# Gated cross-attention: the streaming loads move from ScalarE's queue to SyncE's, and one product of three steps moves ahead of attend

## The chip, the core and the metric

One core of a Trainium2 chip runs the kernel. The metric is the time of one execution in microseconds (us), the median of several runs. The core's engines are TensorE (PE: matrix products), VectorE (DVE), ScalarE (ACT), GpSimd (POOL) and SyncE (SP), which here only issues DMAs; ScalarE issues some too. Each engine works through its own list of instructions in order, and they wait for each other by semaphores.

## The reference

For 32 batches of 112 query rows (512 wide) and 375 memory rows (256 wide), all in float32:

```python
memory_proj = einsum('bme,de->bmd', memory, W_mem)
scores = einsum('bnd,bmd->bnm', hidden, memory_proj) / sqrt(512)
attn = softmax(scores)
memory_context = einsum('bnm,bmd->bnd', attn, memory_proj)
gate = sigmoid(einsum('bnf,df->bnd', concat([hidden, memory_context]), W_gate) + b_gate)
fused = hidden + gate * memory_context
out = fused * rsqrt(mean(fused ** 2) + 1e-6) * norm_w
```

## The kernel before

The kernel never builds memory_proj. It takes q = x W_mem (256 wide), scores q against memory itself, and turns attn times memory (called am, 112 x 256) into the context by a product with W_mem, and into its share of the gate by a product with a matrix wga made once. Every operand of a product is split in a high and a low part, and each product is three: high by high, high by low, low by high. ScalarE makes the high parts (`high`, L570), VectorE or GpSimd the low ones (`low`, L766 and L977).

Batches come in groups of 8; the 896 rows of a group are 7 tiles of 128 rows for the gate, the context and the output. A loop of steps, written out on every engine, does in **step s** (I number the steps by this s):

- TensorE: `score(s)`; the pieces of q for a coming stretch of batches (in steps that are 2, 3, 6 or 7 within their group; two pieces in 2 and 3, where `both` is true); `gate_x`, the gate's product over x for a coming tile, 12 products; `attend(s - 1)`, which makes am(s - 1); then for the tile of this step `gate_am` (the gate's product over am) and `context`. In the steps where `both` is true `gate_x` stands behind `attend`, in the others ahead of it.
- VectorE finds the row maximum (`maximum`), and ScalarE takes exponentials(s). The result is transposed in 32 x 32 blocks by VectorE (`turn_p`) and moved to its place by four DMAs of SyncE (`move_p`, called **p(s)** in the text, into pT_raw); ScalarE's `pT_high` and VectorE's `pT_low` split it for `attend(s)` of the next step. ScalarE's `pT_high(s - 1)` stands ahead of exponentials(s), and VectorE's `pT_low(s - 1)` behind `turn_p(s)`.
- am(s - 1) goes the same way: ScalarE (L618), `turn_am`, four DMAs (`move_am`, **am(s - 1)** in the text, into amT_raw), `amT_high` and `amT_low` in the next step, and then `gate_am`.
- SyncE: `move_p(s)`, `move_am(s - 1)`, and `finish` of the tile of the step before, which loads one x tile for later (L283) and stores one output tile (L290). Steps 3, 11, 19 and 27 have no `finish`.
- ScalarE issues, right behind exponentials(s), `load_mems(s + 2)`, a load of 760 KB that holds a batch's memory in two layouts, and in steps 2, 4 and 6 of a group (there are 8 in the loop) `load_xT`, 672 KB or 448 KB of the next group's x transposed. Three buffers hold mems, so load n waits until GpSimd has made the low parts of batch n - 3:

```python
act.wait_ge(memT_lo_ready, n - RAW + 1)
act.wait_ge(mem_lo_ready, n - RAW + 1)
act.dma_start(raws[n % RAW], mems_d[n]).then_inc(mems_loaded[n % RAW], 16)
```

DMAs that SyncE issues go through one hardware queue (q1), ScalarE's through another (q10).

Of the kernel before, what the change touches and what calls it, by code (L numbers as in the profile page):

```python
# [13 lines left out]
BATCHES, ROWS, D = 32, 112, 512  # L14
# [8 lines left out]
DC, EC = D // P, E // P  # L23
# [5 lines left out]
RAW = 3  # L29
UNITS = [(0, 336), (336, 336), (672, 224)]  # L30
N_UNITS = len(UNITS)
# [24 lines left out]
def tile_at(step):  # L56

    group, of = divmod(step - TILE_LAG, GROUP)
    return TILES * group + of if 0 <= group < GROUPS and of < TILES else None
# [7 lines left out]
def x_half_at(step):  # L67

    group, of = divmod(step - TILE_LAG, GROUP)
    return TILES * group + of + 2 if of > 0 else None  # L70
# [24 lines left out]
def x_load_at(step):  # L95

    group, of = divmod(step, GROUP)
    if of in (2, 4, 6) and group + 1 < GROUPS:
        return group + 1, of // 2 - 1
    return None  # L100


def build_gated_cross_attention(nc, x_d, xT_d, mems_d, first_d, wmT_d, wgT_d, b_d, nw_d, out_d):
    ctx = ExitStack()
    with ctx:
        def sb(name, shape, dt=F32):
            return ctx.enter_context(nc.sbuf_tensor(name, shape, dt))
# [4 lines left out]
        def sem(name):  # L112
            return ctx.enter_context(nc.semaphore(name))
# [10 lines left out]
        xT_raw = sb("xT_raw", [P, DC * COLS])  # L124
# [31 lines left out]
        raws = [mems_raw[:, 0], mems_raw[:, 1], first_raw[:]]  # L156
# [67 lines left out]
        xT_loaded = [sem(f"xT_loaded{i}") for i in range(N_UNITS)]  # L224
        memT_loaded = [sem(f"memT_loaded{i}") for i in range(RAW)]
        mems_loaded = [sem(f"mems_loaded{i}") for i in range(RAW)]
        x_loaded = [sem(f"x_loaded{i}") for i in range(X_SLOTS)]
        y_stored = [sem(f"y_stored{i}") for i in range(2)]
        xT_hi_ready, xT_lo_ready = sem("xT_hi_ready"), sem("xT_lo_ready")
        memT_hi_ready, memT_lo_ready = sem("memT_hi_ready"), sem("memT_lo_ready")  # L230
        mem_hi_ready, mem_lo_ready = sem("mem_hi_ready"), sem("mem_lo_ready")
# [17 lines left out]
        def _(sp):  # L249
            def load_xT(g, unit):  # L250
                c, n = UNITS[unit]
                if g > 1 or (g == 1 and unit > 0):
                    sp.wait_ge(xT_lo_ready, N_UNITS * (g - 1) + unit + 1)
                sp.dma_start(xT_raw[:, DC * c:DC * (c + n)],
                             xT_d[g, :, DC * c:DC * (c + n)]).then_inc(xT_loaded[unit], 16)
# [19 lines left out]
            def move_am(n):  # L275
                sp.wait_ge(blocks_am_ready, n + 1)
                if n >= 2:
                    sp.wait_ge(amT_lo_ready, n - 1)
                for q in range(Q):
                    sp.dma_start(amT_flat[n % 2][:, q], blocks_am_rows[n % 2][q]).then_inc(am_turned[n % 2], 16)  # L280

            def load_x(tile):
                sp.dma_start(x_rows[:, tile % X_SLOTS], x_d[tile]).then_inc(x_loaded[tile % X_SLOTS], 16)  # L283
# [10 lines left out]
            c, n = UNITS[1]  # L294
# [30 lines left out]
            load_x(0)  # L325
            load_x(1)
            load_xT(1, 0)
            load_x(2)
            load_x(3)

            for s in range(OPENING, ENDING):
                move_p(s)
                move_am(s - 1)
                if tile_at(s - 1) is not None:
                    finish(tile_at(s - 1))
            n = ENDING
# [18 lines left out]
        def _(pe):  # L355
# [67 lines left out]
            def gate_x(t, kinds=slice(0, 3)):  # L423
                if t == 1:
                    pe.wait_ge(wga_lo_ready, 1)
                if t >= 3:
                    pe.wait_ge(z_ready, t - 2)
                c = t % TILES * P
                for left, right in ((xT_hi, wgx_hi), (xT_hi, wgx_lo), (xT_lo, wgx_hi))[kinds]:
                    for i in range(DC):  # L430
                        mm = pe.matmul(gate_ps[t % 3][:], left[:, i, c:c + P], right[:, i],  # L431
                                       start=left is xT_hi and right is wgx_hi and i == 0, stop=False)
                if kinds.stop == 3:
                    mm.then_inc(gate_x_done, 1)
# [94 lines left out]
            for s in range(OPENING, ENDING):  # L529
                t = tile_at(s)  # L530
                both = len(q_pieces_at(s)) == EC
                score(s)
                if both:
                    for g, unit, half in q_pieces_at(s):
                        q_piece(g, unit, half)
                if x_half_at(s) is not None and not both:
                    gate_x(x_half_at(s))
                attend(s - 1)
                if x_half_at(s) is not None and both:
                    gate_x(x_half_at(s))  # L540
                if not both:
                    for g, unit, half in q_pieces_at(s):
                        q_piece(g, unit, half)
                if t is not None:
                    gate_am(t)
                    context(t)

            n = ENDING
# [19 lines left out]
        def _(act):  # L568
# [63 lines left out]
                act.wait_ge(z_ready, t + 1 + i)  # L632
                act.activation(z[:, t % 2, cols], z[:, t % 2, cols], ACT.Tanh, scale=0.5).then_inc(tanh_ready, 1)  # L633

            def load_mems(n):
                act.wait_ge(memT_lo_ready, n - RAW + 1)
                act.wait_ge(mem_lo_ready, n - RAW + 1)
                act.dma_start(raws[n % RAW], mems_d[n]).then_inc(mems_loaded[n % RAW], 16)

            def load_xT(g, unit):  # L640
                c, n = UNITS[unit]
                act.wait_ge(xT_lo_ready, N_UNITS * (g - 1) + unit + 1)
                act.dma_start(xT_raw[:, DC * c:DC * (c + n)],
                              xT_d[g, :, DC * c:DC * (c + n)]).then_inc(xT_loaded[unit], 16)

            half = DC // 2
            c, n = UNITS[0]
            act.wait_ge(first_loaded, 16)
# [21 lines left out]
            c, n = UNITS[1]  # L670
# [36 lines left out]
            for s in range(OPENING, ENDING):  # L707
                t, before = tile_at(s), tile_at(s - 1)
                pT_high(s - 1)
                exponentials(s)  # L710
                if s + 2 < BATCHES:
                    load_mems(s + 2)
                if x_load_at(s) is not None:
                    load_xT(*x_load_at(s))
                if before is not None:
                    square(before)
                amT_high(s - 2)
                split_memT(s + 1)
                if len(q_pieces_at(s)) == EC:
                    for g, unit, half in q_pieces_at(s):  # L720
                        q_high(g, unit, half)
                    split_mem(s)
                    attended(s - 1)
                else:
                    attended(s - 1)
                    split_mem(s)
                    for g, unit, half in q_pieces_at(s):
                        q_high(g, unit, half)
                if x_unit_at(s) is not None:
                    split_xT(*x_unit_at(s))  # L730
                if t is not None:
                    tanh(t)

            n = ENDING
# [356 lines left out]
```

## Time and profile before

| | |
|---|---|
| median of 3 runs | 300.57 us (298.49 to 303.77) |
| profiled execution, its own time | 300.57 us |
| its span on the core | 298.7 us |
| TensorE busy | 277.9 us (93%) |
| VectorE, ScalarE, GpSimd busy | 187.6, 172.9, 190.6 us |
| DMA: moved, mean rate | 61.41 MB, 206 GB/s |
| share of the DMA engines' time, q1 and q10 | 41.3% and 24.5% |

The span is what the profile covers; the execution's time has 1.87 us more around it. A busy TensorE is not one at its peak, as its products are pipelined and their ends are modelled. The page cuts the span in 40 slices of some 7.5 us each.

### The profile page before, as it was taken

What the parts mean: (1) busy time and instruction counts of PE and PEld (TensorE: products, weight loads), DVE (VectorE), ACT (ScalarE), POOL (GpSimd) and SP (SyncE); (2) the same over time, 40 slices, a digit from 0 to 9 for tenths busy, and PEclk for the clock granted to TensorE, in tenths of its full rate; (3) what the DMA queues carried; (4) which work ended last, traced back from release to release, by engine and by line L of the source; (5) the groups of instructions that cost most, each with busy time, mean ns of one, the idle gap of its engine ahead of it and who ended that gap; (6) DMA issues with size and microseconds to landing.
All of it is one profiled execution on the core that took longest, in us unless ns stands there. A gap on an engine that the chain in (4) does not pass through costs nothing.

```text
span 298.7 us, 4880 instructions
## 1 busy us (share of the span) xinstructions
PE 277.9 (93%) x1479; PEld 239.8 (80%) x1479; DVE 187.6 (63%) x356; ACT 172.9 (58%) x363; POOL 190.6 (64%) x257
## 2 busy tenths in 40 slices
PE   8999949999999999999999999789999999999681
PEld 4977938879888998779888988678988998887561
DVE  4995726765566736775666735566666646666465
ACT  4875644754757744754667744745666745665332
POOL 1094715976796944976796945697496955697102
PEclk9999968999999999999999999999999999999998
DMA  7959596757676685848676686558756656663422
GB/s 276 423 191 317 150 286 201 250 162 255 206 206 219 183 307 141 277 126 260 212 206 218 171 257 202 170 204 275 215 157 175 206 162 203 170 205 99 119 81 77
DMA packets 52873, 61.41 MB, mean 206 GB/s; under 512 B 38640, under 2 KB 38896, under 8 KB 52592
## 3 DMA queue, kind: packets, MB, share of 16 engines
q1 hardware_dynamic: 47808, 35.27, 41.3%
q10 hardware_dynamic: 5040, 25.83, 24.5%
q8 instruction: 12, 0.20, 0.3%
q14 instruction: 13, 0.11, 0.1%
HBM read 43.25 MB, written 7.34 MB: 169 GB/s over the span
## 4 chain that ended last, share of the span: by engine, by line
PE 64%; POOL 9%; DVE 7%; DMA 7%; SPq 5%; ACT 4%; issue 2%; DVEq 0%; ACTq 0%; POOLq 0%
PE gate_ps L431 18%; POOL xT_lo L977 4%; DMA pT_raw<-blocks_p 4%; PE ctx_ps L359 3%; PE ctx_ps L361 3%; PE ctx_ps L366 3%; PE gate_ps L359 3%; PE gate_ps L361 3%; DMA amT_raw<-blocks_am 3%; PE gate_ps L366 3%; PE q_ps L366 3%; PE q_ps L359 3%; PE q_ps L361 3%; PE score_ps L366 3%; SPq L273 3%; PE score_ps L359 3%
## 5 line engine op out<-in xcount | busy, mean ns | idle before, releaser
L977 POOL TENSOR_TENSOR memT_lo<-mems_raw,memT_hi 128x376 fp32r<-128x376 f32 x42 | 42.0, 1019 | 34.7 <-ACT memT_hi L570 34.7
L977 POOL TENSOR_TENSOR mem_lo<-mems_raw,mem_hi 128x256 fp32r<-128x256 f32 x66 | 48.4, 760 | 4.6 <-ACT mem_hi L570 4.0
L1002 POOL TENSOR_TENSOR guarded<-meansq,eps 128x1 f32<-128x1 f32 x27 | 9.2, 342 | 56.1 <-ACT work L628 56.0
L633 ACT ACTIVATE work<-work 128x512 f32<-128x512 f32 (+1 forms) x29 | 17.7, 615 | 26.4 <-DVE work L808 26.1
L603 ACT ACTIVATE probs<-score_ps,shift 112x375 f32<-112x375 f32 x32 | 18.3, 571 | 25.2 <-DVE shift L779 25.2
L570 ACT ACTIVATE wgc_hi<-pT_raw 128x384 fp32r<-128x384 f32 x32 | 16.6, 519 | 25.2 <-DMA pT_raw<-blocks_p 25.2
L815 DVE SCALAR_TENSOR_TENSOR ctx_ps<-work,ctx_ps 128x512 f32<-128x512 f32 x26 | 18.1, 696 | 19.8 <-ACT work L633 15.6
L977 POOL TENSOR_TENSOR xT_lo<-xT_raw,xT_hi 128x336 fp32r<-128x336 f32 (+1 forms) x36 | 30.0, 862 | 0.3
L431 PE MATMUL gate_ps<-wgx_hi,xT_hi 128*128 128x512 f32 x108 | 29.2, 392 | 0.0
L431 PE MATMUL gate_ps<-wgx_lo,xT_hi 128*128 128x512 f32 x108 | 29.0, 391 | 0.0
L431 PE MATMUL gate_ps<-wgx_hi,xT_lo 128*128 128x512 f32 x108 | 28.9, 389 | 0.0
L779 DVE TENSOR_REDUCE shift<-score_ps 112x1 f32<-112x375 f32 x32 | 17.5, 547 | 14.9 <-PE score_ps L366 14.6
L618 ACT ACTIVATE am<-am_bank,share 112x256 f32<-112x256 f32 x32 | 15.1, 472 | 19.4 <-issue 16.7
L832 DVE SCALAR_TENSOR_TENSOR work<-ctx_ps,rstd,norm_w 128x512 f32<-128x512 f32 x26 | 19.5, 750 | 10.6 <-POOL rstd L1004 10.5
L808 DVE TENSOR_TENSOR work<-gate_ps,b_gate 128x512 f32<-128x512 f32 (+1 forms) x29 | 19.3, 667 | 10.7 <-PE gate_ps L366 10.7
L785 DVE STREAM_TRANSPOSE blocks_p<-probs 128x384 f32<-128x384 f32 x32 | 18.4, 576 | 9.5 <-ACT probs L603 6.7
L359 PE MATMUL gate_ps<-wga_hi,amT_hi 128*128 128x512 f32 x56 | 18.4, 410 | 6.2 <-ACT amT_hi L570 6.1
L431 PEld LDWEIGHTS gate_ps<-wgx_lo,xT_hi 128*128 128x128 f32 x108 | 20.3, 188 | 4.5
L977 POOL TENSOR_TENSOR memT_lo<-first_raw,memT_hi 128x376 fp32r<-128x376 f32 x20 | 20.7, 1056 | 4.7 <-ACT memT_hi L570 4.7
L431 PEld LDWEIGHTS gate_ps<-wgx_hi,xT_lo 128*128 128x128 f32 x108 | 20.2, 188 | 4.2
L977 POOL TENSOR_TENSOR mem_lo<-first_raw,mem_hi 128x256 fp32r<-128x256 f32 x30 | 23.2, 802 | 0.4
L766 DVE TENSOR_TENSOR wgc_hi<-pT_raw,wgc_hi 128x384 fp32r<-128x384 f32 x32 | 20.0, 623 | 4.7 <-ACT wgc_hi L570 4.7
(143 smaller groups left out, 701.7 us busy)
## 6 DMA issues: line engine op xcount, KB each, us to landing
mems_raw<-in_mems ACTq DMA_DIRECT2D x18, 760.0 KB, 5.0
x_rows<-in_x SPq DMA_DIRECT2D x28, 256.0 KB, 3.4
out<-work SPq DMA_DIRECT2D x27, 256.0 KB, 3.4
first_raw<-in_mems ACTq DMA_DIRECT2D x9, 760.0 KB, 4.9
pT_raw<-blocks_p SPq DMA_DIRECT2D x128, 48.0 KB, 3.3
amT_raw<-blocks_am SPq DMA_DIRECT2D x128, 32.0 KB, 2.1
xT_raw<-in_xT ACTq DMA_DIRECT2D x5, 672.0 KB, 6.4
mems_raw<-in_mems SPq DMA_DIRECT2D x2, 760.0 KB, 5.2
```

Source lines behind the costliest of these rows:

```text
L359: pe.matmul(out, l_hi, r_hi, start=first and i == 0, stop=False)
L361: pe.matmul(out, l_hi, r_lo, start=False, stop=False)
L366: mm = pe.matmul(out, l_lo, r_hi, start=False, stop=last and i == len(lefts) - 1)
L431: mm = pe.matmul(gate_ps[t % 3][:], left[:, i, c:c + P], right[:, i], start=left is xT_hi and right is wgx_hi and i == 0, stop=False)
L603: act.activation(probs[0:ROWS, 0:KEYS], scores[:, 0:KEYS], ACT.Exp, bias=shift[:, n % 2:n % 2 + 1], accum_out=total[:, n % 2:n % 2 + 1]).t ...
L633: act.activation(z[:, t % 2, cols], z[:, t % 2, cols], ACT.Tanh, scale=0.5).then_inc(tanh_ready, 1)
L766: return dve.tensor_tensor(out, in_, high.bitcast(F32), ALU.subtract)
L785: dve.transpose(turned_p[n % 2], probs_blocks).then_inc(blocks_p_ready, 1)
L808: dve.tensor_tensor(z[:, t % 2, cols], gate_ps[t % 3][:, cols], b_gate[:, cols], ALU.add).then_inc(z_ready, 1)
L815: dve.scalar_tensor_tensor(out=bank[:, cols], in0=z[:, t % 2, cols], scalar=1.0, in1=bank[:, cols], op0=ALU.add, op1=ALU.mult).then_inc(u_ ...
L832: dve.scalar_tensor_tensor(out=y[:, t % 2, cols], in0=bank[:, cols], scalar=rstd[:, t % 2:t % 2 + 1], in1=norm_w[:, cols], op0=ALU.mult, o ...
L977: return pool.tensor_tensor(out, in_, high.bitcast(F32), ALU.subtract)
```

## The change

Two things are edited. First, ScalarE's `load_mems` and `load_xT` are removed with their two calls in its loop, and SyncE issues these loads: one, load_mems(5), ahead of the loop, between the first x rows, and then in each step s load_mems(s + 3) and the step's load_xT, behind `move_am(s - 1)` and ahead of `finish`. The load that ScalarE would have issued in step s + 1 is thus in SyncE's step s; that of xT stays in step s. Each keeps its waits. Second, `gate_x` stands ahead of `attend` in the steps with `both` too. Of those, steps 10, 18 and 26 have a `gate_x`.

```diff
@@ SyncE
             load_x(1)
             load_xT(1, 0)
+            load_mems(5)
             load_x(2)
             load_x(3)
 
             for s in range(OPENING, ENDING):
                 move_p(s)
                 move_am(s - 1)
+                if s + RAW < BATCHES:
+                    load_mems(s + RAW)
+                if x_load_at(s) is not None:
+                    load_xT(*x_load_at(s))
                 if tile_at(s - 1) is not None:
                     finish(tile_at(s - 1))
@@ TensorE
                 if both:
                     for g, unit, half in q_pieces_at(s):
                         q_piece(g, unit, half)
-                if x_half_at(s) is not None and not both:
+                if x_half_at(s) is not None:
                     gate_x(x_half_at(s))
                 attend(s - 1)
-                if x_half_at(s) is not None and both:
-                    gate_x(x_half_at(s))
@@ ScalarE
                 pT_high(s - 1)
                 exponentials(s)
-                if s + 2 < BATCHES:
-                    load_mems(s + 2)
-                if x_load_at(s) is not None:
-                    load_xT(*x_load_at(s))
                 if before is not None:
                     square(before)
```

SyncE's list before, from p(18) on; x4 are the four pieces of p or am:

```order
L273 DMA pT_raw<-blocks_p 128x1x96 x4
L280 DMA amT_raw<-blocks_am 128x1x64 x4
L283 DMA x_rows<-in_x 128x512
L290 DMA out<-work 128x512
L273 DMA pT_raw<-blocks_p 128x1x96 x4
L280 DMA amT_raw<-blocks_am 128x1x64 x4
```

SyncE's list now, from p(18) to the load of step 19 (mems_raw and first_raw are the three buffers of mems):

```order
L273 DMA pT_raw<-blocks_p 128x1x96 x4
L280 DMA amT_raw<-blocks_am 128x1x64 x4
L266 DMA mems_raw<-in_mems 128x1520
L254 DMA xT_raw<-in_xT 128x1344
L283 DMA x_rows<-in_x 128x512
L290 DMA out<-work 128x512
L273 DMA pT_raw<-blocks_p 128x1x96 x4
L280 DMA amT_raw<-blocks_am 128x1x64 x4
L266 DMA mems_raw<-in_mems 128x1520
```

Between am(17) and p(19) there were an x row and a store, and now there are four issues; am(18) has a load behind it too.

TensorE's list before, from the last products of step 18's q pieces to the score of step 19 (am_bank is attend's bank, wgc_hi holds the split p):

```order
L366 MATMUL q_ps1<-xT_hi,wm_lo 128x336 x4
L359 MATMUL am_bank<-mem_hi,wgc_hi 112x256 x3
L361 MATMUL am_bank<-mem_lo,wgc_hi 112x256 x3
L366 MATMUL am_bank<-mem_hi,wgc_hi 112x256 x3
L431 MATMUL gate_ps1<-wgx_hi,xT_hi 128x512 x4
L431 MATMUL gate_ps1<-wgx_lo,xT_hi 128x512 x4
L431 MATMUL gate_ps1<-wgx_hi,xT_lo 128x512 x4
L359 MATMUL score_ps<-memT_hi,qT_hi 112x376 x2
```

TensorE's list now, the same place:

```order
L371 MATMUL q_ps1<-xT_hi,wm_lo 128x336 x4
L436 MATMUL gate_ps1<-wgx_hi,xT_hi 128x512 x4
L436 MATMUL gate_ps1<-wgx_lo,xT_hi 128x512 x4
L436 MATMUL gate_ps1<-wgx_hi,xT_lo 128x512 x4
L364 MATMUL am_bank<-mem_hi,wgc_hi 112x256 x3
L366 MATMUL am_bank<-mem_lo,wgc_hi 112x256 x3
L371 MATMUL am_bank<-mem_hi,wgc_hi 112x256 x3
L364 MATMUL score_ps<-memT_hi,qT_hi 112x376 x2
```

The twelve products of `gate_x` have gone from behind attend(17) to ahead of it; the same is so in steps 10 and 26, and no other product has moved.

## Rows read from the trace of the kernel before

**Rows 1.** The page, 40 slices of the span: TensorE's granted clock in tenths.

```profile
PEclk9999968999999999999999999999999999999998
```

**Rows 2.** Waits, whole span: engine line waited for: us in total, times, longest.

```profile
PE gate_ps L359 <- ACT amT_hi L570: 6.1, 4, 3.1
```

**Rows 3.** Timeline, steps 3 to 5: start us, us, engine line op out<-in [idle before <-releaser].

```profile
37.22 0.38 ACTq L638 DMA_DIRECT2D first_raw<-in_mems  x1
...
42.69 1.19 PE L359 MATMUL gate_ps<-wga_hi,amT_hi 128*128 128x512 f32 x2 [3.10 <-ACT amT_hi L570]
...
47.48 0.50 PE L359 MATMUL score_ps<-memT_hi,qT_hi 128*112 128x376 f32 x2
...
55.09 0.50 PE L359 MATMUL score_ps<-memT_hi,qT_hi 128*112 128x376 f32 x2
```

**Rows 4.** Busy time by stretch: us, busy (x count) per engine, PEclk, DMA share, GB/s.

```profile
43.00:45.00 2.00, 2.00 (x6) 1.52 (x6) 0.81 (x4) 1.85 (x5) 1.66 (x2) 0.50 0.89 312
```

**Rows 5.** Timeline of TensorE, the first score product of steps 11, 13, 27, 29.

```profile
105.99 0.51 PE L359 MATMUL score_ps<-memT_hi,qT_hi 128*112 128x376 f32 x2
...
121.77 0.57 PE L359 MATMUL score_ps<-memT_hi,qT_hi 128*112 128x376 f32 x2
...
243.05 0.51 PE L359 MATMUL score_ps<-memT_hi,qT_hi 128*112 128x376 f32 x2
...
258.18 0.50 PE L359 MATMUL score_ps<-memT_hi,qT_hi 128*112 128x376 f32 x2
```

**Rows 6.** Timeline, steps 18 to 21: SyncE's issues, TensorE's products, waits for landings.

```profile
165.96 1.87 SPq L283 DMA_DIRECT2D x_rows<-in_x  x1
...
170.74 1.07 PE L431 MATMUL gate_ps<-wgx_hi,xT_hi 128*128 128x512 f32 x4
...
172.06 2.48 SPq L280 DMA_DIRECT2D amT_raw<-blocks_am  x4
...
173.46 0.51 PE L359 MATMUL score_ps<-memT_hi,qT_hi 128*112 128x376 f32 x2
...
176.10 0.53 ACT L570 ACTIVATE wgc_hi<-pT_raw 128x384 fp32r<-128x384 f32 x1 [4.55 <-DMA pT_raw<-blocks_p]
...
178.34 0.61 PE L366 MATMUL am_bank<-mem_hi,wgc_hi 128*112 128x256 f32 x3 [0.33 <-DVE wgc_hi L766]
...
188.55 0.71 PE L359 MATMUL gate_ps<-wga_hi,amT_hi 128*128 128x512 f32 x2 [1.99 <-ACT amT_hi L570]
...
191.45 0.57 PE L359 MATMUL score_ps<-memT_hi,qT_hi 128*112 128x376 f32 x2
```

**Rows 7.** Timeline, steps 16 and 17, which are ordinary ones.

```profile
155.81 2.49 SPq L280 DMA_DIRECT2D amT_raw<-blocks_am  x4
...
156.11 2.14 POOL L977 TENSOR_TENSOR mem_lo<-mems_raw,mem_hi 128x256 fp32r<-128x256 f32 x3
...
157.36 0.50 PE L359 MATMUL score_ps<-memT_hi,qT_hi 128*112 128x376 f32 x2
...
158.34 0.59 SPq L283 DMA_DIRECT2D x_rows<-in_x  x1
...
158.98 0.43 SPq L290 DMA_DIRECT2D out<-work  x1
...
159.23 0.33 ACTq L638 DMA_DIRECT2D mems_raw<-in_mems  x1
...
160.47 2.49 SPq L273 DMA_DIRECT2D pT_raw<-blocks_p  x4
```

**Rows 8.** Timeline, opening: a burst of loads by SyncE, and the landing behind it.

```profile
20.91 0.60 SPq L314 DMA_DIRECT2D work<-in_wmT  x1
...
28.69 0.52 ACT L570 ACTIVATE wgc_hi<-pT_raw 128x384 fp32r<-128x384 f32 x1 [2.31 <-DMA pT_raw<-blocks_p]
```

**Rows 9.** Chain that ended last, within 33 to 58 us: start us, us, what.

```profile
38.04 4.07 DMA amT_raw<-blocks_am
```

**Rows 10.** DMA issues from 30.3 to 33.6 us: count, KB each, median us to landing.

```profile
pT_raw<-blocks_p SPq DMA_DIRECT2D x4, 48.0 KB, 2.0
```

More of the change, by code:

```diff
@@ L633, in tanh @@
                 act.activation(z[:, t % 2, cols], z[:, t % 2, cols], ACT.Tanh, scale=0.5).then_inc(tanh_ready, 1)
[L635 to L644, printed above, removed]
             half = DC // 2
```

## The prediction

> **What bounds the kernel now.** I read the page's slices first: TensorE's granted clock is full nearly everywhere [rows 1], and the view of waits then shows how little this engine waits; the largest item is its own first gate product over the attended rows waiting for ScalarE's amT_hi, 6.1 us in four places [rows 2]. So TensorE's program order sets the time, and a change can only win where it stands or lose by making it stand. Next I read the timeline by steps, from one score to the next. An ordinary step takes 7.61 us (47.48 to 55.09) [rows 3] and holds no gap. The reader is to see three exceptions: step 3, which ends at 47.48, holds a stand of 3.10 us and runs on at half the clock (1.2 GHz) [rows 3, 4]; steps 11 and 12 with 15.78 us (105.99 to 121.77), steps 19 and 20 with 17.99 us (173.46 to 191.45), and steps 27 and 28 with 15.13 us (243.05 to 258.18) [rows 5, 6]. The last pair has no stall, so the same work costs 15.13 us, and the three pairs carry 0.65, 2.86 and 0 us of stall.
>
> **ScalarE's issues go.** 27 loads of mems and 8 of xT leave ScalarE's queue. They cost it an issue of 0.38 us each (the one at 37.22) [rows 3], but TensorE waits for ScalarE only where ScalarE itself waits for a landing [rows 2, 6]. An ordinary step has room for the issues beside its 7.61 us. I take 0, bounds 0 and -0.3 (one issue in a step that is late anyway).
>
> **SyncE gets them.** Its ordinary step holds p 2.49, am 2.49, x row 0.59 and store 0.43 [rows 7], 6.0 us. A load by this queue took 0.60 us (the one at 20.91, the nearest row of a large load on this queue) [rows 8]. With one load 6.6, with two 7.2 us, of 7.61. By time: am ends at 158.30, GpSimd has finished mem_lo(s) at 158.25, so the new wait is over as the queue comes to it; load, x row and store would end at 158.30 + 0.6 + 0.6 + 0.45 = 160.0, and p is due at 160.47 [rows 7]. Behind the waiting load stand the x row, the store and the next p; ScalarE and then attend wait for that p. Cost 0 in the 18 of 26 steps that have no xT load, with a cover of 0.5 us. Where a step has an xT load as well, p would start about 0.1 us late; p has more than that to spare, as ScalarE's copy of it stands ahead of exponentials, which wait for the score of their own step anyway, and attend stands behind a score and a gate product. 0 again; if the issue stretched to the 1.87 us that an x row took beside two large loads [rows 6], the cover would be gone (rival two).
>
> **Loads behind am instead of beside it.** At 37.22 ScalarE hands in a load while SyncE is at am(1); its last piece, issued at 38.04, takes 4.07 us [rows 3, 9]. Pieces followed 0.7 us later by a load on the same queue took 2.0 us [rows 10]. Now no large load is handed in until am is. The Trainium skill (DMA: Bandwidth & Descriptors, Queues, rings and completion order) says that a DMA engine takes turns between the rings of different queues and consumes each ring in order; rows 9 and 10 agree with that. The same page's rules for kernel authors say that spreading DMAs over issuing engines saves only sequencer time, by which moving them back would cost those issues and nothing else: the sum would then be the three pairs' move of the gate product alone, three times the 0.9 worked out below, +2.7 us, in place of the sum below.
>
> *Step 3.* am(1) lands at 38.04 + 2.0 = 40.0, the gate product starts 0.58 us after that (42.11 to 42.69) [rows 3, 9], at 40.6 in place of 42.69: 2.1 us sooner. But p(3) is next. It is handed in behind four x rows, xT(1,0) and now load 5 as well: from 38.69 on 2,456 KB. A burst on this queue alone (512, 384 and 760 KB, then four pieces) ran from 20.91 to 28.69, 7.8 us [rows 8]; the other 800 KB at the 312 GB/s of 43 to 45 us [rows 4] add 2.6. So p(3) lands at 49.1, and the second half of attend(3) starts 2.24 us behind a landing (176.10 to 178.34) [rows 6], at 51.35. Then some 0.35 us, and gate and context, 2.90 us (188.55 to 191.45) [rows 6]: step 5 starts at 54.6 against 55.09, -0.5. TensorE, that came early, stands for some 3 us ahead of it. It stood 3.10 us before 42.69 and then ran at 0.50, so that 2.9 us of products took 4.79 (42.69 to 47.48) [rows 3, 4]: the price of that, 0 to 1.9, I take in the middle, 1.0, since the stand now falls in two parts. **Step 3: +0.5**, bounds -3.2 (p(3) lands by 46.4, two microseconds behind its last issue, no fall of the clock) and +2.7.
>
> **The gate product ahead of attend** (steps 10, 18, 26). A gate product of x takes 2.72 us (170.74 to 173.46) [rows 6], and attend(17) ends that much later, at 173.46 instead of 170.74, so am(17) is handed in at 174.8 instead of 172.06 [rows 6]. Step 18 itself is as long as before. am(17) lands at 174.8 + 1.9 (to its last piece) + 2.0 = 178.7, the gate product over it, in step 19, can start at 179.3; its place is 0.35 us behind the row at 178.34, less the 0.33 that this one waited, 178.4. **+0.9** in each of the three pairs, bounds +0.5 (its wait hidden in part behind attend's own) and +2.0 (if the load right behind the pieces hurts them as at 38.04).
>
> **What this pushes on SyncE.** am(17) is done at 177.3; then come load, xT load, x row and store until 179.4, and only then p(19), which is due at 176.6 (3.1 us into step 19; 157.36 to 160.47) [rows 7]. These 1,944 KB stand ahead of it in one ring: 7.8 us + 288 KB at 312 GB/s, 0.9, gives 8.7 [rows 4, 8], bounds 7.8 and the 10.1 us that the same bytes took over both queues (165.96 to 176.10) [rows 6]; I take 8.7, as its row is of one queue, which this is now. p(19) lands at 177.3 + 8.7 = 186.0. Attend(19) has its second half at 188.2, and with gate and context step 21 starts at 188.2 + 0.35 + 2.9 = 191.5, bounds 190.6 and 192.9. Its place without this would be 173.46 + 15.13 + 0.9 = 189.5. So steps 19 and 20 take 18.0 us with the change. In steps 11 and 12, now 15.78, **+2.2**; in steps 19 and 20, now 17.99, **0**: there am(18)'s late landing, the 1.99 us before 188.55 [rows 6], goes, and p(19)'s takes its place. Steps 27 and 28 have no xT load; p(27) is handed in from 5.3 us into the step on, behind 1,272 KB, and lands by 10.3; step 28 starts at 8.4, and the second half of its attend stands 4.5 us further in (score 1.0, gate product 2.7, first half 0.7), so it needs that landing, with 2.24 us on top, by 12.9 only. What counts is the late am: **+0.9**.
>
> The moved xT load also makes another p late in each group (that of steps 3, 5, 7 instead of 2, 4, 6). Step 7 is long and hides it; step 5's p, handed in about 3.1 us into its step, lands some 6 us after that, and attend needs it, by the reckoning above, 4.5 - 2.24 = 2.3 us into a step that starts 7.61 us or more after the last. 0, bounds 0 and +0.7 for each of three.
>
> **Sum.** 0.5 + 2.2 + 0 + 0.9 = +3.6 on a span of 298.7 us, 302.3; the profiled execution took 300.57, which is 1.87 more than its span, and is the median of the three runs too. **304.2 us**, or 1.2% slower. The gain of the change is taken by what stands next in line each time, a large burst ahead of p.
>
> **Rivals.**
> *One, it becomes faster.* The single ring drains at its better end: p(3) lands by 46.4 and p(19) by 185.1. Then step 3 gives -3.2, steps 11 and 12 +1.3, 19 and 20 -0.9, 27 and 28 +0.5: -2.3, **298.3 us**. For it: the loads start 0.9 us sooner in an ordinary step (158.30 against 159.23) [rows 7]. Against: 1,944 KB handed in within 2 us.
> *Two, SyncE becomes the bound.* Issues of this queue stretch when large loads are pending: 1.87 us at 165.96 against 0.59 at 158.34 [rows 6, 7]. SyncE's step reaches 7.61 us when a load's issue takes 1.6 us. If each took the 1.87, some 22 steps would grow by 0.3 us: +6.6 on the forecast, **310.8 us**. Against: that row is one among many ordinary ones.
> *Three, nothing comes of it.* The am pieces that are no longer hurt pay for the moved product, and p(19) is not late: the pairs then take 15.13 + 0.9 = 16.0 us, so +0.3, -2.0 and +0.9, with step 3's +0.5 a sum of -0.3: **300.3 us**. It wants p(19) to land by 184.2.
>
> **How the numbers follow.** Forecast 0.50 (302 to 307), rival one 0.24, two 0.13, three 0.13. The range reaches from a little under rival one's centre nearly to rival two's: 297.5 to 309. Two per cent, about what a measurement of this kernel can tell from no change (its runs went from 298.49 to 303.77), is 294.6 and 306.6: faster 0.05, being rival one with the bounds of step 3 exceeded; slower 0.18, rival two and the upper bounds of the pairs; the same 0.77.
>
> **What would show it.** Right: am(1)'s last piece lands within 2.1 us and the stall of 3.10 us is near 1; a new stall of 2 to 3 us before attend(3); gate product of step 11, 19 and 27 about 0.9 us late on amT_hi; steps 11 and 12 near 18 us; ScalarE's longest waits for pT landings at steps 12 and 20; ordinary steps at 7.61. Wrong: ordinary steps longer (SyncE), pT landing within 7 us of the first load ahead of it, or a pair shorter than 15.8 us. The prediction fails on the high side if the single ring makes every p late, and on the low side if the clock stays full in step 4.

## The result, and the profile of the changed kernel

| | before | changed |
|---|---|---|
| median of 3 runs | 300.57 us (298.49 to 303.77) | 316.81 us (314.52 to 317.41) |
| ratio, 95% interval | | 1.0559 (1.0411 to 1.0709) |
| profiled execution, its span | 300.57, 298.7 us | 317.96, 316.1 us |
| mean granted clock of TensorE | 0.984 | 0.958 |

The change makes the kernel 5.6% slower; 304.2 us was forecast, with a range up to 309. The profiled execution of the changed kernel is the slowest of its four and had a lower clock than the other three (0.958 against 0.968 to 0.975), so the ratio leaves it out, and the account by steps below has a difference a little larger than the ratio. In the page's slices the one dip of the clock before [rows 1] has become three, and one more in the ending:

```profile
PEclk9999996899999999699999999599999999999798
```

The view of waits: engine, line, releaser, us in total, times, longest. The item of [rows 2] has shrunk from 6.1 to 4.2 us and has no long part left. The item that stood second before has grown past it: the first half of attend waits for the split p, 14.4 us in place of 3.3 (the first line is from before).

```profile
PE am_bank L359 <- ACT wgc_hi L570: 3.3, 3, 2.4
...
PE am_bank L364 <- ACT wgc_hi L573: 14.4, 6, 5.0
PE gate_ps L364 <- ACT amT_hi L573: 4.2, 6, 1.0
```

Timeline, steps 3 and 4 (start, length, instruction, idle before it and its releaser), to be read beside [rows 3]: step 3 now ends at 44.46, and its stand is 0.98 in place of 3.10 us. Step 4 holds a new one of 5.02 us, and ends at 59.39, 14.93 us long.

```profile
41.58 0.70 PE L364 MATMUL gate_ps<-wga_hi,amT_hi 128*128 128x512 f32 x2 [0.98 <-ACT amT_hi L573]
...
44.46 0.57 PE L364 MATMUL score_ps<-memT_hi,qT_hi 128*112 128x376 f32 x2
...
52.93 0.52 ACT L573 ACTIVATE wgc_hi<-pT_raw 128x384 fp32r<-128x384 f32 x1 [7.46 <-DMA pT_raw<-blocks_p]
...
53.50 0.98 PE L364 MATMUL am_bank<-mem_hi,wgc_hi 128*112 128x256 f32 x3 [5.02 <-ACT wgc_hi L573]
...
59.39 0.50 PE L364 MATMUL score_ps<-memT_hi,qT_hi 128*112 128x376 f32 x2
```

Timeline, steps 19 to 21, beside [rows 6]: SyncE hands in mems, xT, an x row and a store within 1.5 us, then p(19) at 188.82. ScalarE waits 5.08 us for its landing, TensorE stands 2.64 us, and its products behind the stand take longer: 1.05 us a pair of the gate's where the same pair took 0.70 at 188.31.

```profile
182.69 0.50 PE L364 MATMUL score_ps<-memT_hi,qT_hi 128*112 128x376 f32 x2
...
186.50 0.54 SPq L266 DMA_DIRECT2D mems_raw<-in_mems  x1
...
187.08 0.43 SPq L254 DMA_DIRECT2D xT_raw<-in_xT  x1
...
188.31 0.70 PE L364 MATMUL gate_ps<-wga_hi,amT_hi 128*128 128x512 f32 x2 [0.72 <-ACT amT_hi L573]
...
188.82 2.82 SPq L273 DMA_DIRECT2D pT_raw<-blocks_p  x4
...
197.27 0.52 ACT L573 ACTIVATE wgc_hi<-pT_raw 128x384 fp32r<-128x384 f32 x1 [5.08 <-DMA pT_raw<-blocks_p]
...
197.85 0.98 PE L364 MATMUL am_bank<-mem_hi,wgc_hi 128*112 128x256 f32 x3 [2.64 <-ACT wgc_hi L573]
...
200.30 1.05 PE L364 MATMUL gate_ps<-wga_hi,amT_hi 128*128 128x512 f32 x2
...
204.82 0.51 PE L364 MATMUL score_ps<-memT_hi,qT_hi 128*112 128x376 f32 x2
```

Timeline of TensorE, steps 11 to 13 and the scores of steps 27 and 29, beside [rows 5]:

```profile
109.81 0.50 PE L364 MATMUL score_ps<-memT_hi,qT_hi 128*112 128x376 f32 x2
...
124.74 0.61 PE L364 MATMUL am_bank<-mem_hi,wgc_hi 128*112 128x256 f32 x3 [2.40 <-ACT wgc_hi L573]
...
132.30 0.57 PE L364 MATMUL score_ps<-memT_hi,qT_hi 128*112 128x376 f32 x2
...
255.16 0.50 PE L364 MATMUL score_ps<-memT_hi,qT_hi 128*112 128x376 f32 x2
...
272.05 0.50 PE L364 MATMUL score_ps<-memT_hi,qT_hi 128*112 128x376 f32 x2
```

Busy time by stretch, in step 12 behind its stand (columns as in [rows 4]): the granted clock is half.

```profile
128.00:130.00 2.00, 2.00 (x6) 1.57 (x5) 0.42 (x1) 1.89 (x2) 2.00 (x4) 0.50 0.34 72
```

The account, from score to score of the two profiled executions:

| steps | before | changed | difference | forecast |
|---|---|---|---|---|
| 3 and 4 | 21.93 | 25.22 | +3.3 | +0.5 |
| 5 | 8.22 | 7.70 | -0.5 | 0 |
| 11 and 12, then 13 | 15.78, 9.01 | 22.49, 7.66 | +6.7, -1.35 | +2.2, 0 |
| 19 and 20, then 21 | 17.99, 8.99 | 22.13, 7.61 | +4.1, -1.4 | 0, 0 |
| 27 and 28 | 15.13 | 16.89 | +1.8 | +0.9 |
| 30 | 3.81 | 5.08 | +1.3 | 0 |
| score of 31 to the end | 29.09 | 31.36 | +2.3 | 0 |
| 2 | 8.25 | 9.19 | +0.9 | 0 |
| ordinary steps | 7.61 | 7.61 | 0 | 0 |

I do not put the ending's 2.3 and step 2's 0.9 us down to the change. Step 2 lies ahead of it and took 8.6 to 9.6 us in all but one of the kernels below; and from the score of step 31 the ending took 29.0 to 31.3 us in them, whatever their edit, mostly by whether the clock fell behind a stand of 1.7 to 2.6 us that all of them have there (30.6 us or more where it fell, 30.1 or less where it did not; it fell in the changed kernel and not in the kernel before).

### The profile page after: what moved, and what is told of

It is laid out like the page before. It is cut to its first block and busy times, and to the rows that moved or that the text cites. A ratio compares the mean times of both kernels' runs of the same rounds, so it can differ in the third digit from the quotient of the medians.

```text
span 316.1 us, 4880 instructions
## 1 busy us (share of the span) xinstructions
PE 285.9 (90%) x1479; PEld 245.2 (78%) x1479; DVE 184.1 (58%) x356; ACT 171.9 (54%) x363; POOL 191.3 (61%) x257
## 5 line engine op out<-in xcount | busy, mean ns | idle before, releaser
L990 POOL TENSOR_TENSOR guarded<-meansq,eps 128x1 f32<-128x1 f32 x27 | 12.0, 444 | 70.8 <-ACT work L631 70.8
L364 PE MATMUL am_bank<-mem_hi,wgc_hi 128*112 128x256 f32 x96 | 17.8, 296 | 14.4 <-ACT wgc_hi L573 14.4
L436 PE MATMUL gate_ps<-wgx_hi,xT_lo 128*128 128x512 f32 x108 | 29.7, 398 | 0.0
L364 PEld LDWEIGHTS am_bank<-mem_hi,wgc_hi 128*112 128x112 f32 x96 | 14.8, 183 | 18.8 <-ACT wgc_hi L573 16.9
L965 POOL TENSOR_TENSOR xT_lo<-xT_raw,xT_hi 128x336 fp32r<-128x336 f32 (+1 forms) x36 | 28.9, 836 | 0.2
L787 DVE STREAM_TRANSPOSE blocks_am<-am 128x256 f32<-128x256 f32 x32 | 14.2, 444 | 20.5 <-ACT am L621 20.2
```

Of the source, the lines that this page charges most:

```text
L364: pe.matmul(out, l_hi, r_hi, start=first and i == 0, stop=False)
L787: dve.transpose(turned_am[n % 2], am_blocks).then_inc(blocks_am_ready, 1)
L965: return pool.tensor_tensor(out, in_, high.bitcast(F32), ALU.subtract)
```

## The experiments

Runs with the same number in the column "before" were made together and share their runs of the kernel before, so the ratio is what compares. The last column names what the run bears on.

| run | median us | before | ratio (95%) | |
|---|---|---|---|---|
| e1 queue alone | 306.69 | 302.06 | 1.0174 (1.0093 to 1.0255) | opening |
| e2 gate product alone | 314.55 | 302.06 | 1.0435 (1.0380 to 1.0490) | am beside a load |
| e3 stands filled | 313.48 | 302.06 | 1.0411 (1.0340 to 1.0482) | the clock's part |
| e4 xT with ScalarE | 311.31 | 302.06 | 1.0309 (1.0226 to 1.0391) | burst shorter |
| e5 e2, four loads behind am | 305.36 | 301.48 | 1.0190 (1.0131 to 1.0249) | e2's cause |
| e6 opening mended | 310.75 | 301.48 | 1.0347 (1.0256 to 1.0439) | step 4 |
| e7 xT a step later | 311.16 | 301.48 | 1.0372 (1.0290 to 1.0454) | steps 12, 20 |
| e8 before, opening mended | 301.16 | 301.48 | 1.0047 (0.9998 to 1.0096) | no gain |
| e9 changed, mended | 306.12 | 299.92 | 1.0221 (1.0151 to 1.0291) | the product's part |
| e10 e9 without the product | 299.47 | 299.92 | 0.9983 (0.9946 to 1.0020) | the queue's part |
| e11 e8 with fills | 300.22 | 299.92 | 1.0000 (0.9958 to 1.0042) | no gain |
| e12 e10, reordered again | 301.97 | 302.26 | 1.0029 (0.9977 to 1.0080) | the stand moves on |

**Each edit alone.** e1 is the changed kernel with the product back behind attend, e2 the kernel before with only this:

```diff
-                if x_half_at(s) is not None and not both:
+                if x_half_at(s) is not None:
                     gate_x(x_half_at(s))
                 attend(s - 1)
-                if x_half_at(s) is not None and both:
-                    gate_x(x_half_at(s))
```

> The loads stand in SyncE's queue as in the changed kernel, and gate_x of steps 10, 18 and 26 is back behind attend. Theory N (p lands late behind the burst in one ring, TensorE stands before the second half of attend, and its granted clock halves behind the stand): am(9) and am(17) are handed in 2.7 us sooner, so the bursts start sooner and p(11) and p(19) land 2.7 us sooner against TensorE; the stands of 2.4 and 2.64 us in steps 12 and 20 shrink to under 1 us, and the clock stays full there. Step 4 and the ending keep their losses (3.3 and 3.5 us together with step 3). About 307 us (305 to 309). Theory M (the single queue costs time wherever it is used, the place of the gate product is nothing): 313 us or more. Theory G (the moved product alone is the loss): 301 us.

> The kernel before, with gate_x of steps 10, 18 and 26 ahead of attend and all loads still issued by ScalarE. Theory N: the gate product over am of steps 11, 19 and 27 comes some 0.9 us late in each pair, and p(11) and p(19) stay behind the same loads as before, as these are issued by ScalarE at its own time: 302 to 304 us. Theory G: 314 us or more. If the two edits simply add, this and the run with the queue alone give +16 us together; if they act together, less.

e1 came out as theory N has it: the stands of steps 12 and 20 are 0.61 and 0.72 us, steps 11 and 12 take 16.96 us, the clock stays full there, and step 4 keeps a stand of 3.29 us with half the clock. e2 missed by 11 us: the product alone costs 12.5 us, nearly what theory G has. Its waits and its timeline in step 19:

```profile
PE gate_ps L359 <- ACT amT_hi L568: 15.2, 7, 3.3
```

```profile
179.15 2.49 SPq L280 DMA_DIRECT2D amT_raw<-blocks_am  x4
...
180.62 0.34 ACTq L636 DMA_DIRECT2D mems_raw<-in_mems  x1
...
185.99 0.42 ACT L568 ACTIVATE amT_hi<-amT_raw 128x256 fp32r<-128x256 f32 x1 [4.47 <-DMA amT_raw<-blocks_am]
...
186.55 0.71 PE L359 MATMUL gate_ps<-wga_hi,amT_hi 128*128 128x512 f32 x2 [3.26 <-ACT amT_hi L568]
```

am(17), 2.7 us later than it was, is handed in from 179.15 to 181.64, and ScalarE's load falls in its midst. It is the meeting of [rows 9] again, at a place where there had been none: a small transfer's pieces and a large load of the other queue, handed in at the same time. The stands are 2.67, 3.26, 2.74 and 2.40 us in steps 11, 19, 27 and 28. The changed kernel does not have them (0.72 at 188.31), as its loads cannot go ahead of am. So e1's 4.6 and e2's 12.5 us add up to about the whole by chance: what e2 loses is not what the changed kernel loses.

**e5: the meeting taken away.** In e2, loads 13, 21, 29 and 30 are handed in by SyncE behind am:

```diff
+BEHIND_AM = (13, 21, 29, 30)
...
                 move_am(s - 1)
+                if s + RAW in BEHIND_AM:
+                    load_mems(s + RAW)
...
-                if s + 2 < BATCHES:
+                if s + 2 < BATCHES and s + 2 not in BEHIND_AM:
```

> The kernel before with gate_x ahead of attend, as in the run with the gate alone (314.6 us), but the loads of batches 13, 21, 29 and 30 are handed in by SyncE behind am(9), am(17), am(25) and am(26) in place of ScalarE's a step later. In that run TensorE stood 2.67, 3.26, 2.74 and 2.40 us for amT_hi in steps 11, 19, 27 and 28, and each time ScalarE's load of 760 KB had been handed in between the pieces of am, whose last ones then took 4.7 us in place of 1.9. Theory C (the move of the product costs by this meeting alone): the four stands fall to under 1 us, 303 to 306 us. Rival L (am is late because attend ends 2.7 us later, whatever else is moved): the stands stay, 312 to 315 us.

305.4 us, within the 303 to 306 of theory C, and rival L is out. In step 19 the load now follows am, and the stand is 0.70:

```profile
177.15 2.48 SPq L281 DMA_DIRECT2D amT_raw<-blocks_am  x4
...
179.73 0.54 SPq L267 DMA_DIRECT2D mems_raw<-in_mems  x1
...
181.52 0.70 PE L362 MATMUL gate_ps<-wga_hi,amT_hi 128*128 128x512 f32 x2 [0.70 <-ACT amT_hi L571]
```

**e3: what the half clock costs.** In the changed kernel, in steps 4, 12 and 20, ahead of attend, 18, 10 and 10 times

```diff
+                    pe.matmul(q_ps[0][:], wm_hi[:, 0, 0:P], wgx_hi[:, 0], start=True, stop=True)
```

> The changed kernel, with 18, 10 and 10 extra products ahead of attend in steps 4, 12 and 20, which fill TensorE's stands there; they write a bank that nobody reads at that time, and nothing of the computation is left out. If part of the loss is the halved clock behind the stands (1.2, 2.9 and 2.3 us by the products' durations at either clock), the three dips of the granted clock go and the time is about 310 us (309 to 312). If the clock costs nothing beside the wait, the stands just get filled, and the time stays at 316.8 us or grows by what the extra products stick out, up to 2 us.

```profile
193.53 2.43 PE L486 MATMUL q_ps<-wgx_hi,wm_hi 128*128 128x512 f32 x10
...
195.79 0.52 PE L365 MATMUL am_bank<-mem_hi,wgc_hi 128*112 128x256 f32 x3
...
199.84 0.51 PE L365 MATMUL score_ps<-memT_hi,qT_hi 128*112 128x376 f32 x2
```

The timeline of step 20 shows the ten products where the stand was. With TensorE at work there the clock stays full in steps 4, 12 and 20, and the ratio falls from 1.056 to 1.041, some 4.5 us; the two intervals touch, so that size is rough. Steps 11 and 12 take 20.12 in place of 22.49 us, steps 19 and 20 take 19.34 in place of 22.13; but steps 13 and 21 take 8.65 and 8.66 us, 1.0 more each, and in step 3, which was not filled, the clock fell this time, for 1.5 us. So the half clock is some 4.5 of the 16 us, less than the 6.4 of the expectation, since a part of what it takes is waited for otherwise. The forecast of 310 us was 3.5 too low, by that and by the kernel before, which was 1.5 us slower in these runs than in the first ones.

**e4 and e7: less ahead of p(11) and p(19).** e4 leaves the loop's xT loads with ScalarE; e7 keeps them in SyncE's queue, a step later:

```diff
-                if x_load_at(s) is not None:
-                    load_xT(*x_load_at(s))
+                if s > OPENING and x_load_at(s - 1) is not None:
+                    load_xT(*x_load_at(s - 1))
```

> The changed kernel, but the eight loads of xT in the loop are ScalarE's again, behind its exponentials, as before; the loads of mems stay with SyncE. Theory N: 672 KB less stand ahead of p(11) and p(19) in their ring, yet the same bytes still move at that time over the other ring. If order in the ring counts, they land some 2 us sooner and the stands of 2.4 and 2.64 us go, with them the clock's fall: 307 us (305 to 310). If only the bytes count, whichever ring they are in, p lands as late as in the changed kernel: 315 to 317 us.

> The changed kernel with each xT load of the loop one step later (steps 3, 5 and 7 of a group in place of 2, 4 and 6), so that 1,272 KB stand ahead of p(11) and p(19) in place of 1,944 KB. Theory N (bytes ahead in the ring): p(11) and p(19) land 7.1 to 7.7 us after the first load in place of 8.8, the stands of 2.4 and 2.6 us in steps 12 and 20 fall to about 1 us, and the clock stays full or nearly so: 307 to 311 us. If something else than the bytes ahead makes p late (the moved product alone), the stands stay: 315 to 318 us.

Both take the long stands away from steps 12 and 20 and leave the clock full there. e7's steps 20 and 21 (step 20 is 8.64 us long, against 13.63 in the changed kernel):

```profile
187.75 0.57 PE L364 MATMUL score_ps<-memT_hi,qT_hi 128*112 128x376 f32 x2
...
193.17 0.60 PE L371 MATMUL am_bank<-mem_hi,wgc_hi 128*112 128x256 f32 x3 [0.69 <-DVE wgc_hi L754]
...
196.39 0.50 PE L364 MATMUL score_ps<-memT_hi,qT_hi 128*112 128x376 f32 x2
...
202.46 0.61 PE L371 MATMUL am_bank<-mem_hi,wgc_hi 128*112 128x256 f32 x3 [1.43 <-DVE wgc_hi L754]
```

So what stood ahead of p was the cause: with 1,272 KB in place of 1,944 KB ahead of them, p(11) and p(19) land 7.6 and 7.9 us after the first load in place of 10.5 and 10.8. Part of it comes back at once: the xT load is now ahead of p(20), and step 21 is 9.30 us in place of 7.61. e4 has stands of 0.55 us at most in steps 12 and 20 too. It does not tell the ring from the time, though, as its expectation meant it to: ScalarE hands in its xT loads at 174.81 and 192.97, 12 us ahead of p(19) and 6 us behind it, so these bytes do not move beside p(19) at all.

```profile
174.81 0.33 ACTq L639 DMA_DIRECT2D xT_raw<-in_xT  x1
...
186.90 2.76 SPq L273 DMA_DIRECT2D pT_raw<-blocks_p  x4
```

That the ring alone is what counts is therefore not shown. [Rows 6] speak against it: before, the same 1,944 KB over both rings made p(18) land 10.1 us after the first of them. e4's time lies between its two forecasts, nearer to the first, as its opening took 26.4 us for steps 3 and 4.

**e6 and e8: the opening.** In e6, p(3) goes ahead of load 5, and three of the large loads behind am(2), as below; besides, load 31 is ScalarE's again. e8 has the same order of the opening in the kernel before, with load 5 handed in by SyncE.

```diff
             load_x(0)
-            load_x(1)
-            load_xT(1, 0)
+            move_p(3)
             load_mems(5)
-            load_x(2)
-            load_x(3)
+            load_x(1)
...
                 move_am(s - 1)
+                if s == OPENING:
+                    load_x(2)
+                    load_xT(1, 0)
+                    load_x(3)
```

> The changed kernel with p(3) handed in ahead of load 5 and behind one x row, the other x rows and xT(1,0) behind p(3) or am(2), and load 31 given back to ScalarE. Theory N (the burst of 2,456 KB ahead of p(3) is what TensorE stood for, 5.0 us, and the half clock came with it): steps 3 and 4 together fall from 25.2 to 17.5 to 19.5 us, and from the score of step 30 to the end 2 to 3 us go: 307 to 310 us in place of 316.8. If the opening's loads only move their cost behind p(3) (to am(2), p(4) or the first tiles' x rows), steps 5 and 6 grow by as much: 314 to 317 us.

> The kernel before, with only its opening changed: load 5 is SyncE's and stands behind am(1) and p(3), p(3) behind one x row, the other x rows and xT(1,0) behind p(3) or am(2). If the meeting of load 5 with am(1) was the stand of 3.10 us and half the clock behind it, steps 3 and 4 together go from 21.9 to about 17.5 us and the kernel takes 297 to 299 us beside some 302 of the kernel before. If the loads that are now later make the first tiles late, 301 to 303 us.

In e6 the stand of 5.02 us is gone (steps 3 and 4 in 20.08 us, 5.1 less), and the ratio is 0.021 lower, a little less than forecast; steps 12 and 20 keep theirs (2.78 and 2.77 us). Step 5 gives 1.3 us back. Its second edit did nothing: step 30 still took 5.36 us with load 31 in ScalarE's hands, as ScalarE still waited 1.61 us for p(29). In e8 the stand of 3.10 us in step 3 is gone as well. Steps 3 and 4 take 20.27 in place of 21.93 us, but step 5 takes 9.47 in place of 8.22, and over 10 runs against 13 nothing is gained: the clock still halves behind what is left of the stands, and the forecast of 297 to 299 us missed. The timeline of e8 in step 3, and its clock from 43 to 45 us:

```profile
39.94 0.61 PE L370 MATMUL am_bank<-mem_hi,wgc_hi 128*112 128x256 f32 x3 [1.33 <-DVE wgc_hi L770]
...
41.53 0.70 PE L363 MATMUL gate_ps<-wga_hi,amT_hi 128*128 128x512 f32 x2 [0.99 <-ACT amT_hi L574]
...
45.94 0.51 PE L363 MATMUL score_ps<-memT_hi,qT_hi 128*112 128x376 f32 x2
```

```profile
43.00:45.00 2.00, 2.00 (x6) 1.62 (x5) 1.10 (x3) 0.91 (x3) 2.00 (x4) 0.50 0.67 91
```

**e9 and e10: is the single queue a loss in itself?** e9 is the changed kernel with e6's opening, e7's xT loads, and in the ending

```diff
             n = ENDING
-            pT_high(n - 1)
             split_memT(n + 1)
+            pT_high(n - 1)
```

e10 is e9 with the product behind attend again, and 5 and 4 products more in step 3.

> The changed kernel with three repairs at once: its opening's loads behind p(3) as in the run e6, each xT load of the loop a step later as in e7, and, in the ending, ScalarE's split_memT(31) ahead of pT_high(29), as it was p(29)'s landing in front of it that made memT_lo(31) late (step 30 took 5.1 us in place of 3.8). If these three places are where the changed kernel's time went, beside some 0.9 us in each of three pairs for the moved product: 303 to 306 us. If there is a loss that lies elsewhere (the single queue as such), 308 us or more.

> The same three repairs, with gate_x of steps 10, 18 and 26 back behind attend, and with 5 and 4 extra products in TensorE's two short stands of step 3 (they write the context's bank before it is used; nothing of the computation is left out). The loads are all in SyncE's queue. If moving the loads costs nothing once they stand behind what TensorE waits for next: 298 to 300 us beside 301.5 of the kernel before. If one queue is worse than two in itself: 302 us or more. Against the run without the product moved back, it should be 3 to 5 us shorter (three times about 0.9 us, and the clock in step 3).

e9 gives 306.1 us, 1.022, just above its forecast; from the changed kernel's 1.056 some 10 us are gone. Step 30 takes 3.82 us, which settles where its 1.3 us went: ScalarE's split of memT(31) had stood behind its wait for p(29). e10 gives 299.5 us, 0.998: with all loads in SyncE's queue the kernel is as fast as before. What is left between e9 and e10, 6.6 us (3 to 5 were expected), is the moved product and whatever e10's nine extra products save in step 3; in the two profiled executions they save nothing there (10.28 and 10.31 us), but where the clock falls in that step they would be worth some 1.5. The product's part shows as one stand for amT_hi after each of the three moves, which makes steps 11, 19 and 27 some 0.99 us longer than in e10 (here step 19 of e9, 8.52 against 7.52), and the rest in steps 12, 20 and 28, where p is late by the same move (8.73, 8.37 and 9.61 against 7.61 us):

```profile
174.74 0.50 PE L367 MATMUL score_ps<-memT_hi,qT_hi 128*112 128x376 f32 x2
...
180.36 0.70 PE L367 MATMUL gate_ps<-wga_hi,amT_hi 128*128 128x512 f32 x2 [0.72 <-ACT amT_hi L576]
...
183.26 0.57 PE L367 MATMUL score_ps<-memT_hi,qT_hi 128*112 128x376 f32 x2
```

**e11 and e12: a version faster than both.**

> The kernel before, its loads still ScalarE's but load 5, with the opening of the run e8, the 5 and 4 extra products in step 3 and split_memT(31) ahead of pT_high(29). If the half clock of 42.5 to 45.5 us in e8 came with the stands of 1.33 and 0.99 us, it stays full now and step 3 falls from 11.9 to about 10 us; the ending gains nothing here, as step 30 took 3.9 us already. 298 to 300 us beside 301.5 of the kernel before, ratio 0.985 to 0.997.

> The run e10 (299.5 us) with its opening ordered once more: load 5 stands ahead of p(3) in place of between p(3) and am(2), x row 1 behind am(2), and x row 3 a step later. In e10 TensorE stood 1.92 us in step 4 for amT_hi, whose pieces had been handed in behind load 5 and x row 1 (last one landed 4.7 us after its issue), and 1.10 us in step 5 for p(4), which stood behind the x rows, xT(1,0) and load 6. If bytes ahead in the ring set both, the first stand falls under 0.3 us and the second by about half: 297 us (296 to 298.5), ratio to the kernel before 0.985 to 0.995. If p(3), now behind 1,016 KB, comes later than its 2 us of slack, a new stand in attend(3) takes the place of the first: 299 to 301 us.

e11 is e8 with e10's extra products and e9's ending. It is also e10 with most loads still ScalarE's, and the two are equal (1.000 and 0.998): the single queue has no loss in itself that these runs can tell. Step 3 fell to 10.34 us with the clock full, as expected; step 4 then stood 2.22 us for am(2) and took 11.66 us, and nothing was won. e12 exchanges, in e10,

```diff
-            move_p(3)
             load_mems(5)
-            load_x(1)
+            move_p(3)
...
                 if s == OPENING:
+                    load_x(1)
                     load_x(2)
                     load_xT(1, 0)
+                if s == OPENING + 1:
                     load_x(3)
```

e10's stand in step 4, and then e12's timeline, where it is gone and has come back in step 5:

```profile
51.80 0.70 PE L367 MATMUL gate_ps<-wga_hi,amT_hi 128*128 128x512 f32 x2 [1.92 <-ACT amT_hi L587]
```

```profile
51.69 0.50 PE L368 MATMUL score_ps<-memT_hi,qT_hi 128*112 128x376 f32 x2
...
57.26 0.61 PE L368 MATMUL am_bank<-mem_hi,wgc_hi 128*112 128x256 f32 x3 [1.63 <-ACT wgc_hi L588]
...
63.81 0.51 PE L368 MATMUL score_ps<-memT_hi,qT_hi 128*112 128x376 f32 x2
```

Its forecast was wrong in the second part: p(4) now stands behind two x rows, xT(1,0) and load 6 all the same, and step 5 takes 12.12 us. No version here beats the kernel before: e8, e10, e11 and e12 are all within half a per cent of it.

## Why the prediction was wrong

**What was right.** TensorE's order does set the time, and the ordinary steps stayed at 7.61 us, so SyncE was not the bound (rival two). am(1) no longer meets a load, and the stand before 41.58 is 0.98 us, as forecast near 1. The wait did move to p in steps 4, 12 and 20. The late am costs some 0.97 us in each of steps 11, 19 and 27 (8.48 to 8.52 us against 7.53 of a pair without a wait), where +0.9 was taken. Rivals one and three are out.

**The step that failed: "what this pushes on SyncE", the price of a late p.** It has two terms that were too small.

*The landing.* For p(19) the burst was taken to give 8.7 us from the first load. Three of its four pieces came 8.2 to 8.8 us after 186.50, but ScalarE needs the fourth, and that was not in before 197.25, 10.75 us after. The stand ends by the last piece. In steps 11 and 12 it was the same (10.5 us). The upper bound of the forecast, 10.1 us, was nearer, though it was exceeded too: it was the row of the same bytes, and the row of this queue alone was preferred to it. This term is worth 2.0 us in each of the two pairs.

*The clock.* It was charged once, 1.0 us in step 4, and not in the pairs, though there a stand of some 2 us was forecast too. The products behind the stand took 1.05 in place of 0.63 us a pair, for 6.8 us; e3, which keeps the clock up there, has 2.4 and 2.8 us less in the two pairs (in steps 19 and 20 its p also landed sooner, so this is not the clock alone). With these two terms added, steps 11 and 12 come to 22.4 us (measured 22.49) and steps 19 and 20 to 22.8 (22.13). That is a check after the fact, as both terms are taken from these runs.

**Steps 3 and 4: mis-sized by the same two.** p(3) was to land 10.4 us after the burst's first issue. It took 13.2 (39.71 to 52.91). The +2.6 us for 800 KB was reckoned at 312 GB/s; the queue moved 355 and 299 GB/s from 45 to 48 and from 48 to 51 us, but only 133 and 206 before that, from 39.7 to 42 and from 42 to 45. Then the stand, 5.0 us and not some 3, came in one part, and the half clock with it. e6 takes the bytes away from ahead of p(3) and the 5.1 us go.

**Steps 27 and 28: the slack of a late p.** They took 1.8 us more, and 0.9 was forecast. p(27) was to land 10.3 us into step 27 and to be needed, with the 2.24 us on top, by 12.9. ScalarE had it at 11.4 (266.56), and the second half of attend started at 13.6 (268.80).

**Left out: the ending.** +1.3 us in step 30, since ScalarE's order puts p(29) ahead of what the next score needs, and p(29) came late. Load 31, an x row and a store now stood ahead of it, but that does not explain it: in e6 load 31 was ScalarE's again, and p(29) was as late. What made it late stays open; e9 shows only where it cost. That a queue makes something late has to be followed through each engine's order behind it.

**Left out: the gains** of 1.35 and 1.4 us in steps 13 and 21. Before, TensorE stood 1.06 us in step 21 (198.97), behind VectorE, which waited 1.58 us for GpSimd; in the changed kernel, later by step 20's stand, VectorE waited 0.44 us there and TensorE not at all. Had both steps kept their waits, the loss would be larger.

**The rule of the Trainium skill** weighed there (DMA: Bandwidth & Descriptors, Rules for kernel authors) held in the sense that matters: e10 has every load in one queue and takes 0.998 of the time before. What cost was the place of the loads ahead of a small transfer, and no loss from the number of rings shows. The sum by that rule alone, the product's move and no more, would have been +2.7 us; e9 against e10 shows up to 6.6, as a late am makes the next p late too.

**What stays open.** Why the fourth piece of p(11) and p(19) came 1.8 to 2.0 us behind the third. In both stretches the core fetched instructions by DMA: the row of queues below, of 194.5 to 197 us (packets, MB, share of 16 engines), has one packet that took 2.5% of 16 engines for 2.5 us, that is one engine for 1.0 us. e3 gives a case without it. In its step 20 the same 1,944 KB stand ahead of p(19), no such packet falls between 185 and 197 us, and all four pieces land 4.8 to 5.5 us after their issue (5.1 to 6.4 in the changed kernel): ScalarE has them 9.4 us after the first load, not 10.8. In its step 12 the packet is there and the landing took 10.8 us. That fits a piece that waits behind the packet, and then some 1.4 of the 2.0 us are that and the rest is the burst itself; it is one case, and no run moved the fetch alone. Nor did a run keep a load at its time and change only its queue.

```profile
q8 instruction: 1, 0.02, 2.5%
```

```profile
184.98 0.54 SPq L267 DMA_DIRECT2D mems_raw<-in_mems  x1
...
194.36 0.52 ACT L581 ACTIVATE wgc_hi<-pT_raw 128x384 fp32r<-128x384 f32 x1 [3.68 <-DMA pT_raw<-blocks_p]
```

## What to carry to other kernels

When loads are put behind a small transfer in the same queue, ask which small transfer is next in that queue: reckon its last piece, not the typical one, behind all bytes handed in shortly ahead of it, and follow it to the first engine that waits. Charge a new stand of TensorE for the slower products behind it too: here filling three of them gave some 4.5 us back. And try an edit in two parts before believing that they add: here one part alone cost 12.5 us by a meeting that the other part removes.

## What the runs showed of the hardware that was not expected

- **A small transfer beside a large load of another queue.** In e2 the pieces of am handed in around ScalarE's 760 KB took 4.7 us (the median of three), with the load right behind the pieces in their own queue (e5) 1.9. The DMA issues of e2 from 180.3 to 181.3 us, and of e5 from 176.5 to 180 us (count, KB each, median us to landing):

```profile
amT_raw<-blocks_am SPq DMA_DIRECT2D x3, 32.0 KB, 4.7
```

```profile
amT_raw<-blocks_am SPq DMA_DIRECT2D x4, 32.0 KB, 1.9
```

- **Issues did not stretch for large loads pending.** With mems, and then xT too, pending in the changed kernel, SyncE's next issues took 0.43 us (187.08 and 187.56). The 1.87 us of [rows 6], on which rival two rested, has others like it in the kernel before (1.42 us at 71.93, 1.55 at 139.40), and e10 has single issues of 1.2 to 1.4 us at 48.77, 73.06, 98.96, 140.08, 165.85, 207.47 and 232.83, of mems loads and of an x row: one now and then. What sets them apart is not shown.
- **A stand does not always cost the clock.** After 1.92 us before 51.80 in e10, the clock from 52 to 54 us was 1.00; after 2.22 us at the same product of e11, it was 0.75, and the last pairs of the context there took 1.05 us (rows below). In step 3, the same two stands of some 1.3 and 1.0 us were followed by the half clock in e1, e3, e6, e7 and e8, where the step took 11.7 to 11.9 us, and not in the changed kernel and e9, where it took 10.3.

```profile
52.00:54.00 2.00, 2.00 (x10) 1.61 (x10) 1.69 (x4) 2.00 (x4) 1.54 (x2) 1.00 1.02 324
```

```profile
52.00:54.00 2.00, 2.00 (x8) 1.29 (x8) 1.50 (x4) 1.93 (x4) 2.00 (x3) 0.75 1.06 371
```
